# A fused layernorm, similarity gate and LoRA layer: key transposes on TensorE for two more pairs, W read in rows, and new orders

### What does this kernel compute?

```python
# x: (4, 4096, 1024) float32
h = layernorm(x)
out = gelu(h)                                   # tanh form
k = out / norm(out)
seq_sim[t] = max over s < t of k[t] . k[s]      # causal, per batch; t = 0 takes ema_sim
ema_sim[t] = k[t] . ema / norm(ema)
novelty = exp(-tau * (w_seq * seq_sim + (1 - w_seq) * ema_sim))
x = x + out * (1 - alpha + alpha * novelty)
z = layernorm(x)
gate = softmax(z @ gate_w.T)                    # 8 experts
t = einsum('nh,erh->ner', z, lora_U)            # rank 16
x = x + z @ weight.T + einsum('ne,eor,ner->no', gate, lora_V, t) / 16
```

### What was edited?

Keys of pairs 3 and 4 and z of slots 2 and 3 are transposed on TensorE and evacuated by VectorE or ScalarE (before, by transposing transfers of the SP queue). W lies in memory as [1024, 1024], so that a partition reads rows of 4 KB, four to a half, where it read 16 KB in one piece. The second half of the first `xo` tile is loaded by the SP queue, not by ScalarE's, so the tables come one place earlier there. Some keys are scaled or evacuated by another engine, and the orders of all five engines are new.

```diff
-NORM = "DADAADADDAAAAAAAADAAADAAADDDDDDD"
-EVAC = "DDADDA------------------------AA"
-ZEVAC = "AD------------A"
-KMOVE = "PPPPPPSSSSSSSSSSSSSSSSSSSSSSSSPP"
-ZMOVE = "PPSSSSSSSSSSSSP"
-TURNS = ("o0 x0 o1 x1 o2 x2 z0 z1 o15 x15 z14 h0 h1").split()
+NORM = "DDDDDAAAAAAADADAAAADADADDDAADDAD"
+EVAC = "DADADDDDAA--------------------DA"
+ZEVAC = "AAAD----------A"
+KMOVE = "PPPPPPPPPPSSSSSSSSSSSSSSSSSSSSPP"
+ZMOVE = "PPPPSSSSSSSSSSP"
+TURNS = ("o0 x0 o1 x1 o2 x2 o3 x3 o4 x4 z0 z1 z2 z3 o15 x15 z14 h0 h1").split()
...
-    wtd = nc.dram_tensor("wt", [128, NCHUNK, D], F32, kind="ExternalInput").ap()
+    wtd = nc.dram_tensor("wt", [D, D], F32, kind="ExternalInput").ap()
...
             if p == 0:
                 e.dma_start(xo[:, 0, 0:512], xd[2048:2176, 0:512]).then_inc(d_x0[2], 16)
+                e.dma_start(xo[:, 0, 512:1024], xd[2048:2176, 512:1024]).then_inc(d_x0[3], 16)
                 return
...
         def base_weights(j):
-            e.dma_start(wTb[:, 4 * j:4 * j + 4, :], wtd[:, 4 * j:4 * j + 4, :]).then_inc(d_w[j], 16)
+            e.dma_start(wTb[:, 4 * j:4 * j + 4, :],
+                        wtd[512 * j:512 * j + 512, :].rearrange("(c q) o -> q c o", q=128)).then_inc(d_w[j], 16)
...
# GpSimd's order, first part
-        floor1(0, 0); var1(1, 0); inverse1(0, 0); rstd1(1, 0); var1(1, 1); shift1(1, 0)
-        rstd1(1, 1); floor1(0, 1); shift1(1, 1); inverse1(0, 1); base_weights(0); lora_weights()
-        var1(2, 0); var1(2, 1); rstd1(2, 0); rstd1(2, 1); ema_norm(); shift1(2, 0); shift1(2, 1)
-        floor1(1, 0); floor1(1, 1); inverse1(1, 0); inverse1(1, 1); var(3); rstd(3); gate_weights()
-        shift(3); floor1(2, 0); inverse1(2, 0); floor1(2, 1); base_weights(1); inverse1(2, 1)
+        var1(1, 0); floor1(0, 0); rstd1(1, 0); inverse1(0, 0); shift1(1, 0); gate_weights()
+        var1(1, 1); var1(2, 0); rstd1(1, 1); rstd1(2, 0); shift1(1, 1); floor1(0, 1); shift1(2, 0)
+        ema_norm(); inverse1(0, 1); floor1(1, 0); lora_weights(); var1(2, 1); inverse1(1, 0)
+        rstd1(2, 1); floor1(1, 1); shift1(2, 1); floor1(2, 0); inverse1(1, 1); var(3); rstd(3)
+        inverse1(2, 0); shift(3); base_weights(0); floor1(2, 1); inverse1(2, 1); var(4); rstd(4)
+        shift(4); floor(3); inverse(3); gate_exp(0); base_weights(1); var(5); rstd(5); shift(5)
...
# TensorE's order, first part
-        similarity(0, 0); similarity(0, 1); key_transposes(1, 1); similarity(1, 0)
-        similarity(1, 1); key_transposes(2, 0); key_transposes(2, 1); similarity(2, 0)
-        similarity(2, 1); similarity(3, 0); z_transposes(0); similarity(3, 1); lora_gate(0)
-        similarity(3, 2); similarity(4, 0); similarity(4, 1); similarity(4, 2); base(0)
-        similarity(4, 3); gated_transpose(0); z_transposes(1); similarity(5, 0); lora_out(0)
+        similarity(0, 0); key_transposes(1, 1); similarity(0, 1); key_transposes(2, 0)
+        similarity(1, 0); similarity(1, 1); key_transposes(2, 1); similarity(2, 0)
+        similarity(2, 1); key_transposes(3, 0); key_transposes(3, 1); similarity(3, 0)
+        similarity(3, 1); key_transposes(4, 0); similarity(3, 2); similarity(4, 0)
+        key_transposes(4, 1); z_transposes(0); similarity(4, 1); lora_gate(0); similarity(4, 2)
+        similarity(4, 3); base(0); similarity(5, 0); gated_transpose(0); similarity(5, 1)
...
# VectorE's order, the part around pairs 2 to 6
-        stats(4, 1); moments(4, 0); stats(5, 0); step_max(0, 0); step_max(0, 1); key_evac(1, 1)
-        first_max(); stats(5, 1); moments(4, 1); gate_power(0); step_max(1, 0); stats(6, 0)
-        normalise(2, 1); moments(5, 0); moments(5, 1); gate_mix(0); step_max(1, 1); moments(6, 0)
-        slot_max(1); stats(6, 1); h_add(0); gate_power(1); key_evac(2, 0); moments(6, 1)
-        normalise(3, 1); h_stats(0); h_moments(0); stats(7, 0); normalise(4, 0); step_max(2, 0)
+        normalise(1, 1); stats(4, 1); key_evac(1, 0); normalise(2, 0); step_max(0, 0)
+        moments(4, 0); step_max(0, 1); moments(4, 1); stats(5, 0); first_max(); step_max(1, 0)
+        gate_power(0); moments(5, 0); key_evac(2, 0); stats(5, 1); stats(6, 0); step_max(1, 1)
+        key_evac(2, 1); moments(5, 1); stats(6, 1); gate_mix(0); step_max(2, 0); h_add(0)
+        key_evac(3, 0); key_evac(3, 1); slot_max(1); h_stats(0); step_max(2, 1); moments(6, 0)
```

More of the change, by code:

```diff
@@ L260, in sp_program @@
         load_own(0); load_other(0); load_own(1); load_other(1); load_own(2); load_other(2)
[L261 to L272, removed]
+        load_own(3); load_other(3); load_own(4); load_other(4); load_own(5); load_own(6)
+        load_other(5); load_other(6); load_own(7); load_other(7); load_other(8); load_own(8)
+        load_other(9); load_own(9); key_move(5, 0); key_move(5, 1); load_other(10); load_own(10)
+        key_move(6, 0); store(0); key_move(6, 1); load_other(11); key_move(7, 0); key_move(7, 1)
+        load_own(11); load_other(12); load_own(12); key_move(8, 0); store(1); key_move(8, 1)
+        z_move(4); store(2); load_other(13); key_move(9, 0); load_own(13); load_other(14)
+        key_move(9, 1); load_own(14); store(3); key_move(10, 0); z_move(5); load_other(15)
+        load_own(15); key_move(10, 1); key_move(11, 0); key_move(11, 1); z_move(6); store(4)
+        key_move(12, 0); key_move(12, 1); store(5); z_move(7); store(6); z_move(8); key_move(13, 0)
+        z_move(9); key_move(13, 1); key_move(14, 0); store(7); z_move(10); key_move(14, 1)
+        z_move(11); store(8); z_move(12); store(9); store(10); z_move(13); store(11); store(12)
         store(13); store(14); store_half(0); store_half(1)
@@ new lines, in pool_program @@
+        shift(9); var(10); rstd(10); h_var(4); h_rstd(4); h_shift(4); shift(10); softmax_exp(3)
+        floor(9); inverse(9); gate_exp(6); softmax_exp(4); gate_exp(7); var(11); rstd(11); h_var(5)
+        shift(11); h_rstd(5); h_shift(5); floor(10); inverse(10); softmax_exp(5); floor(11)
+        inverse(11); h_var(6); h_rstd(6); h_shift(6); var(12); var(13); var(14); rstd(12); rstd(13)
+        shift(12); gate_exp(8); h_var(7); softmax_exp(6); h_rstd(7); shift(13); floor(12)
+        inverse(12); h_shift(7); rstd(14); gate_exp(9); h_var(8); shift(14); h_rstd(8); h_var(9)
@@ new lines, in pool_program @@
+        h_rstd(9); softmax_exp(7); h_shift(8); h_shift(9); floor(13); inverse(13); gate_exp(10)
+        gate_exp(11); gate_exp(12); h_var(10); h_rstd(10); softmax_exp(8); floor(14); inverse(14)
+        var(15); rstd(15); shift(15); h_var(11); h_shift(10); gate_exp(13); h_var(12); h_rstd(11)
+        h_rstd(12); softmax_exp(9); floor(15); h_shift(11); inverse(15); h_shift(12)
+        softmax_exp(10); h_var(13); lines(); h_rstd(13); h_shift(13); softmax_exp(11); gate_exp(14)
+        softmax_exp(12); h_var(14); h_rstd(14); h_shift(14); softmax_exp(13); softmax_exp(14)
@@ L422, in pe_program @@
+        h_rstd(15); h_shift(15)
     def pe_program(e):
@@ L557, in pe_program @@
[L557 to L580, removed]
@@ new lines, in pe_program @@
+        similarity(3, 1); key_transposes(4, 0); similarity(3, 2); similarity(4, 0)
+        key_transposes(4, 1); z_transposes(0); similarity(4, 1); lora_gate(0); similarity(4, 2)
+        similarity(4, 3); base(0); similarity(5, 0); gated_transpose(0); similarity(5, 1)
+        z_transposes(1); lora_out(0); similarity(5, 2); similarity(5, 3); lora_gate(1)
+        z_transposes(2); base(1); similarity(6, 0); gated_transpose(1); similarity(6, 1)
+        similarity(6, 2); lora_out(1); lora_gate(2); z_transposes(3); similarity(6, 3)
@@ new lines, in pe_program @@
+        similarity(7, 0); similarity(7, 1); similarity(7, 2); gated_transpose(2); similarity(7, 3)
+        similarity(7, 4); lora_gate(3); base(2); lora_out(2); similarity(8, 0); similarity(8, 1)
+        gated_transpose(3); similarity(8, 2); similarity(8, 3); similarity(8, 4); lora_gate(4)
+        similarity(8, 5); base(3); lora_out(3); similarity(9, 0); gated_transpose(4)
+        similarity(9, 1); similarity(9, 2); similarity(9, 3); base(4); similarity(9, 4)
+        similarity(9, 5); similarity(10, 0); lora_gate(5); lora_out(4); similarity(10, 1)
@@ new lines, in pe_program @@
+        similarity(10, 2); similarity(10, 3); gated_transpose(5); similarity(10, 4)
+        similarity(10, 5); base(5); similarity(11, 0); lora_out(5); lora_gate(6); similarity(11, 1)
+        similarity(11, 2); similarity(11, 3); similarity(11, 4); similarity(11, 5)
+        similarity(11, 6); gated_transpose(6); base(6); lora_out(6); similarity(12, 0)
+        similarity(12, 1); similarity(12, 2); lora_gate(7); similarity(12, 3); similarity(12, 4)
+        similarity(12, 5); gated_transpose(7); base(7); similarity(12, 6); similarity(12, 7)
@@ new lines, in pe_program @@
+        lora_out(7); similarity(13, 0); lora_gate(8); similarity(13, 1); similarity(13, 2)
+        similarity(13, 3); similarity(13, 4); gated_transpose(8); similarity(13, 5)
+        similarity(13, 6); lora_gate(9); similarity(13, 7); base(8); lora_out(8); similarity(14, 0)
```

(108 more changed lines are left out.)

85 lines of the change are left out of this document (8 added, 77 removed).

### Where does the old version spend its time?

The page is one execution under the profiler, slowest core; times in us unless marked ns, Lnnn a source line. Parts: engine busy times, 40 slices in busy tenths (PEclk is TensorE's granted clock), DMA queues, the critical chain, the costliest instruction groups (busy, mean ns, idle before and its releaser), DMA issues.

```text
span 252.7 us, 4780 instructions; the slowest of 8 cores (248.5 to 252.7 us)
## 1 busy us (share of the span) xinstructions
PE 205.8 (81%) x1234; PEld 110.0 (44%) x1234; DVE 183.4 (73%) x441; ACT 124.2 (49%) x162; POOL 103.6 (41%) x206
## 2 busy tenths in 40 slices
PE   0002840199898999979999999999999999999984
PEld 0002730055454545534645445454464545455541
DVE  0599473799979999797788787667678658844643
ACT  2379939249797925746480736272472130221040
POOL 0389425067547247235154512725445413130300
PEclk9999977579999999999999999999999999999999
DMA  5999999973998994997976042470354040441024
GB/s 107 319 324 274 198 248 204 133 105 107 231 259 218 166 268 113 272 187 172 262 162 156 3 80 88 127 127 15 114 82 83 0 104 23 150 160 67 0 86 166
DMA packets 46249, 37.65 MB, mean 149 GB/s; under 512 B 39056, under 2 KB 39184, under 8 KB 45968
## 3 DMA queue, kind: packets, MB, share of 16 engines
q1 hardware_dynamic: 45072, 34.09, 54.8%
q0 software_dynamic: 576, 2.64, 6.6%
q10 hardware_dynamic: 576, 0.63, 0.7%
HBM read 22.16 MB, written 8.39 MB: 121 GB/s over the span
## 4 chain that ended last, share of the span: by engine, by line
PE 41%; DMA 21%; issue 12%; DVE 11%; ACT 7%; POOL 5%; SPq 1%; DVEq 1%; ACTq 1%; POOLq 0%
PE psq L467 27%; DMA xo<-x 12%; PE psb L512 8%; DMA xm<-x 6%; DVE cmax L656 3%; POOL lexp L368 3%; DMA y<-gm 3%; ACT junk L859 2%; ACT go L851 2%; PE psb L543 1%; PE psb L526 1%; DVE st L623 1%; PE psf L497 1%; ACT gm L851 1%; DVE gm L737 1%
## 5 line engine op out<-in xcount | busy, mean ns | idle before, releaser
L467 PE MATMUL psq<-kT 128*128 128x512 bf16 (+6 forms) x672 | 130.1, 348 | 15.4 <-DVE kT L639 12.4
L467 PEld LDWEIGHTS psq<-kT 128*128 128x128 bf16 x672 | 62.9, 101 | 71.6 <-issue 19.3
L656 DVE TENSOR_REDUCE cmax<-psq 128x1 f32<-128x512 f32 (+3 forms) x84 | 47.3, 577 | 10.3 <-PE psq L467 9.2
L512 PE MATMUL psb<-wTb,z2T 128*128 128x512 bf16 x224 | 50.6, 379 | 0.0
L884 ACT ACTIVATE z2tok<-gm,hnb,hrs 128x1024 bf16<-128x1024 f32 x15 | 18.5, 1236 | 43.3 <-POOL hnb L361 43.3
L368 POOL TENSOR_TENSOR lexp<-cE,lsub 128x8 f32<-128x8 f32 x15 | 25.1, 1673 | 34.1 <-DVE lsub L709 34.1
L851 ACT ACTIVATE gm<-xm,nb,rs 128x1024 f32<-128x1024 f32 x15 | 18.5, 1233 | 28.8 <-POOL nb L333 15.9
L512 PEld LDWEIGHTS psb<-wTb,z2T 128*128 128x128 bf16 x224 | 21.5, 98 | 24.1
L851 ACT ACTIVATE go<-xo,nb,rs 128x1024 f32<-128x1024 f32 x16 | 19.7, 1228 | 1.9 <-POOL nb L309 1.8
L443 PE MATMUL ptr<-tablesb,ktok 128*128 128x128 bf16 x64 | 6.8, 276 | 16.5 <-DVE ktok L633 16.5
L688 DVE SCALAR_TENSOR_TENSOR gm<-gm,gate,xm 128x1024 f32<-128x1024 f32 x15 | 19.1, 1275 | 0.9 <-DVE gate L681 0.9
(11 more groups left out here) (113 smaller groups left out, 251.8 us busy)
## 6 DMA issues: line engine op xcount, KB each, us to landing
xm<-x SPq DMA_DIRECT2D x15, 512.0 KB, 9.1
xo<-x SPq DMA_DIRECT2D x15, 512.0 KB, 7.7
y<-gm SPq DMA_DIRECT2D x15, 512.0 KB, 3.8
wTb<-wt POOLq DMA_DIRECT2D x2, 1024.0 KB, 14.7
y<-gm SPq DMA_DIRECT2D x2, 256.0 KB, 2.2
kT<-ktok SPq DMA_TRANSPOSE x24, 3.9
ugb<-ug POOLq DMA_DIRECT2D x1, 272.0 KB, 12.7
xm<-x ACTq DMA_DIRECT2D x1, 256.0 KB, 5.8
```

What stands on the lines that cost most here:

```text
L467: mm = e.matmul(psq[:, n % 3, 0:w + ema], kT[:, c, own_col(m):own_col(m) + 128], kT[:, c, first - ema:first + w], start=(c == 0), stop=(c ...
L512: e.matmul(ps[:, o, :], z2T[:, m % 2, c, :], wTb[:, c, 512 * o:512 * o + 512], start=(c == 0), stop=False, skip_group_check=True)
L656: e.reduce_max(cmax[:, m, j:j + 1], psq[:, n % 3, ema:ema + 128 * tiles], axis=AX.X).then_inc(q_red, 1)
```

### How long did it take before?

| | |
|---|---|
| time, median of 3 | 255.69 us (254.63 to 255.84) |
| profiled execution | 254.29 us, span of the slowest core 252.7 us |
| TensorE (PE) busy | 205.8 us, 81% |
| VectorE (DVE) busy | 183.4 us, 73% |
| ScalarE (ACT) busy | 124.2 us, 49% |
| GpSimd (POOL) busy | 103.6 us, 41% |
| moved by DMA | 37.65 MB in 46249 packets, 39056 of them under 512 B |

### What was expected?

TensorE was taken to bound the kernel from 80 us on. 255.7 - 8 (wait) - 1 (start) + 2.5 (transposes) was written as about 249.5, put at 250.0 us for small new waits; range 245.5 to 256.0.

### Did it help?

Change in run time: -2.9%.

The changed kernel takes 247.45 us (median of 4 runs, 246.63 to 247.78), against 255.16 us before (254.31 to 255.84): a ratio of 0.9708, 95% interval 0.967 to 0.9747. A kernel on all 8 cores has a second, slower state in some of its executions, so every ratio here compares fast executions alone, while medians are of all. The span of the slowest core goes from 252.7 to 246.1 us.

The account below looks back on a forecast made before the run.

Parts of the forecast that it names:

- What bounds the kernel: From 80 us to the end TensorE bounds; the end moves with when it becomes steadily busy, plus work it gains.
- The wait that the order sets: TensorE's 9.27 us wait for pair 2's keys, evacuated on VectorE behind pair 6's late tile: 8 us recovered by the new order.
- The transposes on TensorE: Six more transpose groups on TensorE, four of keys and two of z: 3 to 4 us, charged as 2.5 us.
- I count nothing: Transfer engines between 50 and 80 us: relieved by fewer transposing transfers, with no gain booked.
- The clock: TensorE before 60 us: busy 0.73 of 10 us at a clock of 0.52, read as badly fed, no term of its own.
- The start: Start of the chain: second x tile in halves and earlier tables begin it up to 1 us sooner.
- The way to the other side: First base product waits for late W's second half until about 55 us or more, stalling about 8 us: 258 us; slower 0.15.

### Why was the prediction right in its time and wrong in its cause?

**The main cause.** The kernel became faster because TensorE gets the keys of pairs 2, 3 and 4 without a long wait between 30 and 50 us: it works 15.76 us there instead of 4.53, and is 9.4 us further at 80 us, of which its added work takes 3.6 us back. Two conditions must hold together. The keys of pairs 3 and 4 must not go through the transfer engines while x and W still load, and no key's evacuation may stand on VectorE behind statistics that wait for a tile of x. With these keys put back on transfers, together with z of slots 2 and 3, the changed kernel goes from 0.9708 of the time of before to 1.0116; z put back alone changes nothing (0.9718). The second condition was tried in the kernel before, with the keys on TensorE, W issued later and the statistics of pair 6 behind the evacuation of the keys of pair 2: it took 0.9964 of its time while the statistics of pair 7 stood ahead of the evacuation of the keys of pair 3, and 0.9693 once they stood behind them and two small shifts were made, one of a key scaling and one of a transfer. In the profiled execution of the kernel at 0.9964, the core on which the tile of pair 7 was not late had a span of 247.5 us, and the slowest core, where TensorE waited 8.2 us behind it, 254.4 us.

**The time: near, and in part by luck.** 250.0 us was forecast, 247.45 us measured. The forecast took 5.7 us off, and 7.7 us went. The sum added up wrongly on the way: 255.7 - 8 - 1 + 2.5 is 249.2, where 249.5 was written. And its one large term, 8 us for one wait, is the worth of several waits that the change removes together.

**What bounds the kernel: right.** It was said that TensorE bounds everything from 80 us on and that the end moves with the time at which it is steadily fed. Its idle time behind 80 us changed by 0.7 us only, and 5.9 of the 6.6 us of the span lie in the work that was left at 80 us.

**The wait that the order sets: seen, and its worth wrong.** The prediction named the evacuation of the keys of pair 2 behind the late tile of pair 6 as the cause, and took 8 of the 9.27 us as recovered by the new place of that evacuation. With the statistics moved alone, the wait fell to 0.65 us as read, and the kernel went to 0.9944 of its time, some 1.4 us of 257.49. The step that failed is the one from the length of a wait to its worth: the keys of pair 3 came by a transfer that was late too, and TensorE waited 3.92 us for it. Behind that stood a third wait, for the tile of pair 7 (6.24 us on VectorE), seen only when the first two had gone. The sum came near because the change removes all three.

**The transposes on TensorE: the sign was wrong.** They were booked as a cost of 2.5 us, and of the transfers taken away it was said "I count nothing". The cost was about right, 209.4 - 205.8 = 3.6 us of work, less what fell in idle time. Its unit isn't in the rows it named: these give 0.61 us for a group of eight at the full clock and 1.06 us at the lower one, where 0.45 and 0.85 us were read, which is nearer the distance from one start to the next (48.44 to 48.90 us in the changed kernel). But with the six put back the kernel took 259.58 us against 257.49 before: a key transfer issued at 36.98 us landed 12.95 us later, and TensorE did nothing from 40 to 50 us. The relief was looked for between 50 and 80 us; it lay between 37 and 50.

That this key transfer meets x and W is in the rows: from 35.3 us the second half of W was in flight for up to 15.1 us, until about the time at which the keys landed. The Trainium skill, "Trainium Kernel Development and Optimization", section "Key Constraints", says that transfers issued from the SP, ACT and POOL queues all run on the same 16 DMA engines and interleave. By that a key transfer on SP shares with W on GpSimd's queue, and the trace agrees: 12.95 us to landing there, 3.2 us for the quickest. No run took x or W away from beside a key transfer, so what each of them adds to the 12.95 us isn't shown.

**The clock.** The prediction read 0.52 between 40 and 50 us and gave it no term. In the first 80 us the granted clock rose from 0.89 to 0.98, so the same work cost less busy time, and the 9.4 us understate what was done. The Trainium skill, "TensorE: Matmul & The Clock Gate", Part 1, says that the throttled state is the default and that activity releases it; in the kernel before, the clock was at its lower level behind the long waits, and in the changed kernel it stood at 1.00 from 30 to 60 us. The gain doesn't hang on it: the kernel before with the keys on TensorE and no late tile ahead of them had a granted clock of 0.69 from 30 to 40 us and 0.63 from 40 to 50 us, and took 0.9693 of the time.

**The start: right, and small.** Up to 1 us was given to the second x tile "in halves" and to the earlier tables. The halves are not new: the kernel before loads that tile in two halves too, and the change only issues the second from the SP queue and not from ScalarE's. The gelu of that tile starts at 12.88 us instead of 14.19, but the first similarity step only at 25.65 instead of 26.18, so 0.5 us of it reaches TensorE. No run took this alone, so its share stays argued.

**The way to the other side: didn't come, by a little.** The first base product was to wait for W until 55 us or more. It began at 54.36 us without a wait, since W, issued up to 36.4 us, took 17.2 us at most, to 53.6 us. With z of slots 2 and 3 back on transfers, two of the eight cores did wait for W, for 0.8 and 0.4 us.

**What stays open.** The late W's share is bounded but not measured: W early in the changed kernel gives 0.975 of before against 0.9708. In the kernel at 0.9693 W is late too, so whether it reaches that time with W early isn't shown. The rows of 4 KB were never undone alone; the kernel at 0.9693 does without them.

### What carries over to other kernels?

A wait on a fixed order is worth no more than the distance to the next thing that would have stopped the same engine. Before booking it, follow the same input for the next two or three tiles (here pair 2 by evacuation, pair 3 by transfer, pair 7 through the statistics) and ask when each would be there with the first wait gone. A single edit that gains little doesn't refute a cause that acts in series: three edits together gave 0.4 per cent, and with the statistics of one more pair moved, and two small shifts, it was 3.1. While bulk loads run, keep small urgent tiles off the transfer engines, even if that adds work to the engine that bounds the kernel, and let nothing urgent stand behind a wait for a load in any engine's order.

### What did the runs show of the hardware that was not expected?

The issue of a transposing transfer wasn't free while x and W loaded: with the keys back on transfers, two of them held the SP queue for 9.90 us from 36.98 us on, 8.39 us of it the longer one, where a single one at 65.01 us in the changed kernel took 1.23 us. The loads behind them started late. And work that TensorE got in pieces between waits didn't always bring the clock back: with the statistics of pair 6 moved alone it was busy 5.84 us between 40 and 50 us where it had been busy 0.73, but at a granted clock of 0.50, the lower level, and the kernel gained 0.6 per cent.
